# Graph attention with its column factor moved from the mask into the values: wide bounds, scores first, values projected beside strip 0

## The chip, the cores and the metric

The kernel runs on all 8 cores of one Trainium2 chip. Each core computes its own rows of the result (416 of 3328 padded rows) and all of the first layer, and no core waits for another. The metric is the device time of the slowest core in microseconds (us).

## The reference, cut to what matters

```python
def layer0(x, adj):                        # adj is 0/1, 3327 x 3327
    ga = sigmoid(concat([adj @ x, x]) @ Wa.T + ba)
    gb = sigmoid(concat([adj @ x, x]) @ Wb.T + bb)
    h = x @ W_sa
    scores = (h @ a_l)[:, None] + (h @ a_r)[None, :]
    e = where(adj != 0, exp(-leaky_relu(scores, 0.01)), 0)
    attn = e / (sum(e, axis=1, keepdims=True) + 1e-05)
    return sigmoid(ga * (attn @ h) + gb * (adj @ (x @ W_gcnb) + b_gcnb))

h = relu(layernorm(x));  x = x + layer0(h, adj)
h = relu(layernorm(x));  x = x + layer1(h, adj)   # softmax attention over h @ E @ h.T
```

For a row i and a column j the factor exp(-leaky_relu(l_i + r_j)) is the smaller of exp(-(l+r)) and exp(-0.01 (l+r)). The kernel divides it by a factor of the row alone, so that one exponential of 0.99 times the score and one minimum are left for each element.

## The kernel before, in words

Every core has the 3328 rows as T = 26 tiles of 128, and the transposed adjacency as 13 strips of 256 columns (two tiles, u = 0 and 1). A strip is read in 5 chunks of 6, 5, 5, 5, 5 tiles of 128 x 256, numbered k = 0 to 64 over the strips.

**The front.** x is loaded in four parts. VectorE (DVE) makes the layer norm's statistics (`x_stats`, `norm_steps` at L576 to L611, the short steps interleaved with other work), GpSimd (POOL) applies it, TensorE (PE) turns the tiles by pairs (`turn_pair`, L1047), ScalarE (ACT) and DVE split each pair into a high and a low half-precision part. `project` (L1040) multiplies a tile by W_sa and W_gcnb together (512 columns, six matmuls in `split_product`, L219) and `small` (L1036) by the six score and gate columns, twelve matmuls of 6 columns for a pair. ACT writes the high parts of V (values) and Y (the neighbour term) with `vy_high` (L390). DVE writes the low part of Y and the correction of V with `vy_low` (L690), two instructions a tile. Nineteen tiles are projected before the scores are known, seven beside strip 0.

**A chunk.** ACT computes its exponentials, one instruction a tile (`expo`, L431, its scale and bias per tile), into a ring of 3 (`WR`). DVE takes the minimum with a factor of the column, `kgcol`, and multiplies by the adjacency, one instruction a tile (`bound`, L769 to L777), each with a semaphore of its own in both directions. ACT rounds the chunk to half precision (`split_high`, L440), DVE subtracts to get the low part (`split_low`, L657), both into a ring of 4 (`XR`). PE multiplies adjacency by Y (`near`, L1110) and the two parts by V (`attended`, L1125).

**What sets the order.** Each engine runs its own list in order, written out by hand. In iteration k, DVE does `split_low(k-2)` and then `bound(k)`, and ACT does `split_high(k-2)` and then `expo(k)`. `expo(k)` waits for `split_low(k-3)`, and `split_high(k)` waits for PE to finish chunk k-4 (`chunk_done`). A finished strip is read in iteration `SUMS_OUT` (L248): `sums_out` and `mixed` (L784 to L806) for its two tiles, with a tanh of ACT between. `mixed` releases the accumulators for which PE's `near` of a later tile waits (L1116). The three accumulator pairs go round by tile, so PE can be at most three tiles ahead of `mixed`. The strip's end (`strip_end`: residual, statistics, norm) is put between the bounds of the next iterations, one step after each, and what is left of it is drained when k % 5 is 2. The norm (`norm` on ACT, L378) then stands in iteration k % 5 = 3 ahead of that iteration's exponentials. PE turns the new rows after that.

**The end.** PE finishes the last strip, DVE sums its two tiles (L868 to L870), and the second layer runs on the core's own rows.

The line numbers in the profile are those of this kernel:

Of the kernel before, what the change touches and what calls it, by code (L numbers as in the profile page):

```python
# [23 lines left out]
P = 128  # L24
H_SCALE = 16.0
# [4 lines left out]
LN_K = 6.931471805599453  # L30
# [13 lines left out]
GROUPS = [(SA, 256), (GC, 256), (SM, 6), (WT, 256), (ED, 256), (ND, 1)]  # L44
G_SA, G_GC, G_SM, G_WT, G_ED, G_ND = range(6)
EARLY = 3
# [7 lines left out]
def build(nc, N, x, strips, w_all, v_all, out):  # L54
# [15 lines left out]
    with ExitStack() as ctx:  # L70
# [22 lines left out]
        smt = sb("smt", [P, T, 6])  # L93
        rab = sb("rab", [P, T, 2])
        bcol, kgcol, eps_col, nodes = (sb(n, [P, T]) for n in ("bcol", "kgcol", "eps_col", "nodes"))
# [3 lines left out]
        gates, tg = sb("gates", [P, 2, 2]), sb("tg", [P, 2, 2])  # L99
# [57 lines left out]
        srmin, nmx_all, gbk, zmax, zmax_all, zsum, zsum_all, zinv, l1scale, lnp, lnp_hi = map(col, range(11))  # L157
# [6 lines left out]
        acc = [ctx.enter_context(nc.psum_tensor(f"acc{b}", [P, 512], F32)) for b in range(6)]  # L164
# [13 lines left out]
        vy_mm, vy_hi, vy_lo, sm_mm, sm_ok = sem("vy_mm"), sem("vy_hi"), sem("vy_lo"), sem("sm_mm"), sem("sm_ok")  # L178
        nmx_ok, gbk_ok, cols_ok, ycols_ok = sem("nmx_ok"), sem("gbk_ok"), sem("cols_ok"), sem("ycols_ok")
        sl_mm, slb_ok = sem("sl_mm"), sem("slb_ok")  # L180
        g_mm, g_hi, g_lo, nd_ok, ones_ok = sem("g_mm"), sem("g_hi"), sem("g_lo"), sem("nd_ok"), sem("ones_ok")
# [3 lines left out]
        gate_in, gate_out, mix_in, mix_out = sem("gate_in"), sem("gate_out"), sem("mix_in"), sem("mix_out")  # L185
# [28 lines left out]
        def e_count(k):  # L214

            s, a, z = chunk(k)
            return s * T + z
# [22 lines left out]
        V_COUNT = [4, 0, 2, 2, 2, 2] + [1] * (PAIRS - 7) + [0]  # L240
        V_BESIDE = [range(sum(V_COUNT[:p]), sum(V_COUNT[:p + 1])) for p in range(PAIRS)]
        V_FIRST = sum(V_COUNT)
        LATE_HIGH = (7, 8, 9)
        S_GROUPS = -(-T // 4)

        V_SOON = (V_FIRST, V_FIRST + 1, V_FIRST + 3, V_FIRST + 5)

# [9 lines left out]
        def _(sp):  # L257
# [30 lines left out]
            sp.wait_ge(mask_ok, T * NS)  # L288
# [9 lines left out]
        def _(pool):  # L298
# [8 lines left out]
            def load_adj(k):  # L307
                s, a, z = chunk(k)

                if k >= AR:  # L310
                    pool.wait_ge(chunk_done, k - AR + 1)
                    pool.wait_ge(mask_ok, e_count(k - AR))
# [61 lines left out]
        def _(act):  # L374
# [15 lines left out]
            def vy_high(m):  # L390
                act.wait_ge(vy_mm, m + 1)

                nc.scalar.activation(yv[:, m, 0:2, 0:D], acc[m % 4][:, :].rearrange("p (q d) -> p q d", q=2), ACT.Copy, scale=V_SCALE).then_inc(vy_hi, 1)  # L393
# [11 lines left out]
            weight_high(G_SA)  # L405
            weight_high(G_GC)
            turned_high(0)
            weight_high(G_SM)
            turned_high(1)
            for p in range(PAIRS):  # L410

                for m in V_BESIDE[p][:2]:
                    vy_high(m)
                if p + 2 < PAIRS:
                    turned_high(p + 2)
                for m in V_BESIDE[p][2:]:
                    vy_high(m)
                if p in LATE_HIGH:
                    weight_high(EARLY + LATE_HIGH.index(p))
            vy_high(V_SOON[0])  # L420
            act.wait_ge(gbk_ok, 1)
            nc.scalar.activation(kgcol[:, :], smt[:, :, 4], ACT.Exp, bias=gbk, scale=-0.01).then_inc(cols_ok, 1)
            nc.scalar.activation(eps_col[:, :], smt[:, :, 5], ACT.Exp, bias=gbk, scale=0.01).then_inc(cols_ok, 1)
# [16 lines left out]
            def split_high(k):  # L440
                s, a, z = chunk(k)
                act.wait_ge(mask_ok, e_count(k))
# [4 lines left out]
            def gate_tanh(i):  # L447
                act.wait_ge(gate_in, i + 1)
                nc.scalar.activation(tg[:, i % 2, :], gates[:, i % 2, :], ACT.Tanh, scale=0.5).then_inc(gate_out, 1)  # L449

            def mix_tanh(i):
                act.wait_ge(mix_in, i + 1)
                nc.scalar.activation(mix[:, i % 2, :], mix[:, i % 2, :], ACT.Tanh, scale=0.5).then_inc(mix_out, 1)

            act.wait_ge(w_split, len(GROUPS))
            spread(0)
            act.wait_ge(slb_ok, 1)
            expo(0)
            for m in range(V_SOON[1], V_SOON[2]):
                vy_high(m)  # L460
            spread(1)
            expo(1)
            for m in range(V_SOON[2], V_SOON[3]):
                vy_high(m)
            for k in range(2, NK + 4):

                if k - 2 < NK:
                    split_high(k - 2)
                if k == 2:
                    for m in range(V_SOON[3], T):  # L470
                        vy_high(m)

                    act.wait_ge(g_mm, 1)
                    nc.scalar.activation(g_hl[:, 0], acc[5][:, :].rearrange("p (m d) -> p m d", m=KC), ACT.Copy, scale=G_SCALE).then_inc(g_hi, 1)
# [9 lines left out]
                if k < NK:  # L484
                    act.wait_ge(slb_ok, chunk(k)[0] // 2 + 1)
                    expo(k)
                if 2 <= k - 7 < S_GROUPS:
# [9 lines left out]
            for u in range(UT):  # L497
                gate_tanh(UT * s + u)
                mix_tanh(UT * s + u)
# [61 lines left out]
        def _(vec):  # L561
# [13 lines left out]

            def norm_steps(a, z):  # L576
# [4 lines left out]

                def after():
                    vec.wait_ge(dve, count[0])

# [765 lines left out]
```

## Time and profile before

| | us |
|---|---|
| median of 3 runs | 528.06 (527.59 to 531.14) |
| the profiled execution, its own time | 526.44 |
| span of its slowest core, first to last instruction | 524.6 |
| spans of the eight cores | 522.0 to 524.6 |
| mean granted TensorE clock of the cores | 0.941 to 0.954 |

The rows further down are of the slowest core (core 7) where they name none. A row of a timeline gives start, duration, engine, line, operation, output and inputs with their shapes, and behind "x" how many instructions are merged. In brackets stands the idle time before it and who ended it. A duration includes the drain of the instruction. The next one on DVE starts somewhat earlier, so spacings of starts are used for sums.

### The profile page before, as it was taken

The page shows a single profiled execution, that of the slowest core. Times are in us where ns is not written, and L with a number is a line of the kernel's source. Part 1 is how long each engine was busy: PE and PEld are TensorE (multiplying, and loading weights), DVE is VectorE, ACT ScalarE, POOL GpSimd, SP SyncE. Part 2 cuts the span into 40 slices and gives each one's busy share as a digit, 9 for nine tenths or more (in the row PEclk, how much of TensorE's full clock was granted, in tenths as well). Part 3 has the DMA queues.
Part 4 walks back from the last instruction along what each step waited for, and adds up shares of the span by engine and source line. Part 5 has one row for each costly group of instructions (what it writes and reads, how often), then busy time and mean ns, then how long its engine had stood idle before and what let it go on. Part 6 is the DMA issues. An engine that isn't in the chain of part 4 may idle for free.

```text
span 524.6 us, 10645 instructions; the slowest of 8 cores (522.0 to 524.6 us)
## 1 busy us (share of the span) xinstructions
PE 456.0 (87%) x4059; PEld 375.1 (71%) x4059; DVE 466.5 (89%) x1247; ACT 327.0 (62%) x609; POOL 81.1 (15%) x118
## 2 busy tenths in 40 slices
PE   8887999789996799799797979797997979986588
PEld 8554658668785678678585858686886858886465
DVE  2999799999999999989998999999999966898984
ACT  0243598669858686767665676867766632447390
POOL 0164101011120101001010101010100000448300
PEclk9999999979998999979897989999898979999799
DMA  7749003526663645535353645555463310820001
GB/s 189 235 61 126 2 1 51 82 26 81 93 82 65 83 88 77 96 42 78 77 82 66 86 86 76 96 74 99 51 89 61 50 40 22 218 64 2 1 0 34
DMA packets 31443, 38.48 MB, mean 73 GB/s; under 512 B 1920, under 2 KB 22304, under 8 KB 31392
## 3 DMA queue, kind: packets, MB, share of 16 engines
q0 software_dynamic: 9360, 22.16, 31.3%
q1 hardware_dynamic: 21264, 14.69, 10.3%
q10 hardware_dynamic: 768, 0.95, 0.7%
q8 instruction: 32, 0.52, 0.4%
q14 instruction: 19, 0.16, 0.1%
HBM read 56.11 MB, written 3.83 MB: 114 GB/s over the span
## 4 chain that ended last, share of the span: by engine, by line
DVE 63%; PE 20%; ACT 8%; issue 6%; DMA 2%; POOL 0%; DVEq 0%; SPq 0%; ACTq 0%; POOLq 0%
DVE work L776 21%; DVE work L661 12%; PE acc L1134 5%; PE acc L1122 5%; PE acc L1248 3%; PE acc L224 3%; ACT hrow L388 2%; DMA work<-in_w 2%; DVE work L890 2%; DVE work L912 2%; DVE mix L794 2%; ACT work L445 2%; DVE hparts L655 1%; DVE rstd L608 1%; DVE stats L618 1%
## 5 line engine op out<-in xcount | busy, mean ns | idle before, releaser
L1122 PE MATMUL acc<-yv,work 128*128 128x258 f16 x1352 | 180.9, 283 | 35.2 <-DVE mix L805 35.2
L1134 PE MATMUL acc<-yv,work 128*128 128x257 f16 x1352 | 177.7, 281 | 5.5 <-DVE work L661 5.4
L1122 PEld LDWEIGHTS acc<-yv,work 128*128 128x128 f16 x1352 | 134.4, 100 | 60.9 <-DVE mix L805 38.3
L1134 PEld LDWEIGHTS acc<-yv,work 128*128 128x128 f16 x1352 | 135.2, 100 | 28.4 <-DVE work L661 6.3
L776 DVE SCALAR_TENSOR_TENSOR work<-work,kgcol 128x256 f32<-128x256 f32 x338 | 147.9, 479 | 6.1 <-ACT work L437 6.1
L437 ACT ACTIVATE work<-work,bcol 128x256 f32<-128x256 f32 x338 | 141.1, 494 | 2.3 <-DVE work L661 2.0
L661 DVE TENSOR_TENSOR work<-work 128x1280 f16<-128x1280 f32 (+1 forms) x65 | 99.8, 1535 | 12.4 <-ACT work L445 12.4
L445 ACT ACTIVATE work<-work 128x1280 f16<-128x1280 f32 (+1 forms) x65 | 84.7, 1303 | 34.0 <-PE acc L1134 21.2
L315 POOL DMA_DIRECT2D work<-in_strips x65 | 34.9, 538 | 317.9 <-PE acc L1134 160.8
L224 PE MATMUL acc<-whi,ht 128*128 128x512 f16 (+3 forms) x224 | 40.8, 273 | 5.1 <-DVE ht L644 3.3
L387 ACT ACTIVATE hparts<-xin,shift,rstd 128x256 f16<-128x256 f32 x26 | 15.4, 592 | 41.9 <-DVE shift L611 41.9
L1248 PE MATMUL acc<-work 128*128 128x257 f16 (+1 forms) x208 | 26.7, 283 | 10.5 <-DVE work L912 9.3
L1248 PEld LDWEIGHTS acc<-work 128*128 128x128 f16 (+1 forms) x208 | 19.7, 100 | 16.6 <-DVE work L912 10.2
L224 PEld LDWEIGHTS acc<-whi,ht 128*128 128x128 f16 (+1 forms) x224 | 17.1, 97 | 19.0 <-DVE ht L644 4.3
L393 ACT ACTIVATE yv<-acc 128x512 f16<-128x512 f32 x26 | 15.1, 596 | 19.5 <-PE acc L224 19.3
L224 PE MATMUL acc<-wlo,ht 128*128 128x512 f16 (+3 forms) x112 | 27.0, 272 | 0.0
L363 POOL TENSOR_TENSOR yv<-yv,mask 128x512 f32<-128x512 f32 (+1 forms) x10 | 14.5, 1451 | 54.6 <-ACT yv L532 54.6
L449 ACT ACTIVATE tg<-gates 128x2 f32<-128x2 f32 x26 | 5.3, 203 | 27.4 <-DVE gates L791 27.4
L890 DVE TENSOR_TENSOR work<-work,yv 128x512 f32<-128x512 f32 (+2 forms) x20 | 19.0, 949 | 2.1 <-POOL yv L363 0.9
L330 POOL TENSOR_SCALAR hrow<-work,rstd,shift 128x256 f32<-128x256 f32 x26 | 14.2, 553 | 35.4 <-DVE shift L611 32.8
L532 ACT ACTIVATE yv<-acc 128x512 f32<-128x512 f32 (+2 forms) x22 | 12.4, 577 | 11.3 <-PE acc L1202 11.3
L1061 PE MATMUL acc<-ident 128*128 128x128 f16 x232 | 15.9, 239 | 2.1 <-POOL ident_bf L305 2.1
(152 smaller groups left out, 543.4 us busy)
## 6 DMA issues: line engine op xcount, KB each, us to landing
work<-in_strips POOLq DMA_DIRECT2D x52, 320.0 KB, 5.1
work<-in_strips POOLq DMA_DIRECT2D x13, 384.0 KB, 5.4
xin<-in_x SPq DMA_DIRECT2D x13, 256.0 KB, 4.6
work<-h_rows SPq DMA_DIRECT2D x2, 1536.0 KB, 12.2
h_rows<-hparts SPq DMA_DIRECT2D x13, 128.0 KB, 2.6
work<-in_x SPq DMA_DIRECT2D x2, 768.0 KB, 14.5
work<-in_x SPq DMA_DIRECT2D x1, 1280.0 KB, 16.1
h_rows<-whi SPq DMA_DIRECT2D x7, 128.0 KB, 3.4
```

What stands on the lines that cost most here:

```text
L224: mm = nc.tensor.matmul(psum, a, c, start=(n == 0), stop=(n == len(terms) - 1))
L315: pool.dma_start(a_ring[:, k % AR, 0:z - a, :], strips[s, :, a:z, :]).then_inc(adj_ready[k % AR], 16)
L387: nc.scalar.activation(hparts[:, n % 4, 0, :], src, ACT.Relu, bias=shift[:, n:n + 1], scale=rstd[:, n:n + 1]).then_inc(hi_ok, 1)
L437: nc.scalar.activation(w_ring[:, k % WR, j - a, :], slb[:, s * SW:(s + 1) * SW], ACT.Exp, bias=bcol[:, j:j + 1], scale=-0.99).then_inc(exp ...
L445: nc.scalar.activation(x_ring[:, k % XR, 0, 0:z - a], w_ring[:, k % WR, 0:z - a], ACT.Copy, scale=KEEP).then_inc(part_hi, 1)
L661: v.tensor_tensor(x_ring[:, k % XR, 1, 0:z - a], w_ring[:, k % WR, 0:z - a], x_ring[:, k % XR, 0, 0:z - a], ALU.subtract).then_inc(part_lo, 1)
L776: v.scalar_tensor_tensor(out=w, in0=w, scalar=kgcol[:, j:j + 1], in1=a_ring[:, k % AR, j - a, :], op0=ALU.min, op1=ALU.mult).then_inc(mask ...
L890: v.tensor_tensor(top, top, sc[h][:, a:z], ALU.max).then_inc(mx_ok, 1)
L1061: nc.tensor.transpose(idle_bank[:, 0:P], ident16[:, :], ident16[:, :])
L1122: nc.tensor.matmul(bank_a(i)[:, 0:D + 2], a_ring[:, k % AR, j - a, c], yv[:, j, (Y_HI, Y_LO)[q], :], start=(j == 0 and q == 0), stop=(j == ...
L1134: mm = nc.tensor.matmul(bank_w(i)[:, 0:D + 1], x_ring[:, k % XR, q, j - a, c], yv[:, j, (V_HI, V_CROSS)[q], 0:D + 1], start=(j == 0 and q ...
L1248: mm = nc.tensor.matmul(acc[i][0:w, 0:D + 1], p_hl[:, q, t, i * P:i * P + w], rows[:, t, q, 0:D + 1], start=(t == 0 and q == 0), stop=(t = ...
```

## The change

What it does:

- The factor of the column goes out of the mask and into V: `ghat` (one value a row of V) multiplies V in PSUM (`v_scale`, two instructions a pair of tiles) and stands in V's column of ones. The minimum in `bound` is now with the constant `TOP`. One instruction covers a whole chunk, or two tiles where steps of a strip's end are put between. One semaphore is left for a chunk (`mask_ok`).
- The front projects only Y with the six small columns (262 columns, one pair of tiles at a time). V is projected beside strip 0 (`project_v`) through three PSUM banks. All V has to be there before PE's first `attended`, which now comes after `near` of both tiles of strip 0.
- Y's and V's low parts are made by pairs of tiles (512 elements). ACT copies the small columns out (`smraw`).
- The inverse root takes 8 short steps for 10, and a strip's mean and variance come from `bn_aggr`.
- The gates' tanh reads the accumulator itself, two instructions a tile. The two tiles of a strip go through the sums side by side. The last strip's two tiles also go together.

```diff
-GROUPS = [(SA, 256), (GC, 256), (SM, 6), (WT, 256), (ED, 256), (ND, 1)]
-EARLY = 3
+GROUPS = [(GC, 256), (SM, 6), (SA, 256), (WT, 256), (ED, 256), (ND, 1)]
+EARLY = 2
...
+        V_BANKS = [acc[2], acc[3], acc[1]]
+        V_AT = {0: range(0, 3), 1: range(3, 6), 2: range(6, 10), 3: range(10, 13)}
...
+            def y_high(p):
+                act.wait_ge(y_mm, p + 1)
+                nc.scalar.activation(yv[:, 2 * p:2 * p + 2, Y_HI, 0:D], y_banks(p)[:, :, 0:D], ACT.Copy, scale=V_SCALE).then_inc(y_hi, 1)
+                nc.scalar.activation(smraw[:, 2 * p:2 * p + 2, :], y_banks(p)[:, :, D:D + 6], ACT.Copy, scale=V_SCALE).then_inc(y_hi, 1)
+            def v_high(p):
+                act.wait_ge(v_scaled, 2 * (p + 1))
+                nc.scalar.activation(yv[:, 2 * p:2 * p + 2, V_HI, 0:D], v_bank(p), ACT.Copy, scale=V_SCALE).then_inc(v_hi, 1)
...
             def gate_tanh(i):
-                act.wait_ge(gate_in, i + 1)
-                nc.scalar.activation(tg[:, i % 2, :], gates[:, i % 2, :], ACT.Tanh, scale=0.5).then_inc(gate_out, 1)
+                for n in range(2):
+                    nc.scalar.activation(tg[:, i % 2, n:n + 1], bank_a(i)[:, D + n:D + n + 1], ACT.Tanh, bias=rab[:, i, n:n + 1],
+                                         scale=half_sm[:, :]).then_inc(gate_out, 1)
...
+                if k in V_AT:
+                    for p in V_AT[k]:
+                        v_high(p)
+                if k == max(V_AT):
+                    act.wait_ge(g_mm, 1)
+                    act.wait_ge(v_lo, PAIRS)
+                    nc.scalar.activation(g_hl[:, 0], ...).then_inc(g_hi, 1)
...
+            def y_low(p):
+                vec.wait_ge(y_hi, 2 * (p + 1))
+                v.scalar_tensor_tensor(out=yv[:, 2 * p:2 * p + 2, Y_LO, 0:D], in0=y_banks(p)[:, :, 0:D], scalar=V_SCALE,
+                                       in1=yv[:, 2 * p:2 * p + 2, Y_HI, 0:D], op0=ALU.mult, op1=ALU.subtract).then_inc(y_lo, 1)
+            def v_scale(p):
+                vec.wait_ge(v_mm, p + 1)
+                for u in range(UT):
+                    v.tensor_scalar(v_bank(p)[:, u], v_bank(p)[:, u], ghat[:, 2 * p + u:2 * p + u + 1], None, ALU.mult).then_inc(v_scaled, 1)
+            def v_cross(p):
+                vec.wait_ge(v_hi, p + 1)
+                v.scalar_tensor_tensor(out=yv[:, 2 * p:2 * p + 2, V_CROSS, 0:D], in0=yv[:, 2 * p:2 * p + 2, V_HI, 0:D],
+                                       scalar=-(CROSS - 1.0), in1=v_bank(p), op0=ALU.mult, op1=ALU.add).then_inc(v_lo, 1)
...
-                for j in range(a, z):
-                    vec.wait_ge(exp_ok, s * T + j + 1)
-                    w = w_ring[:, k % WR, j - a, :]
-                    v.scalar_tensor_tensor(out=w, in0=w, scalar=kgcol[:, j:j + 1], in1=a_ring[:, k % AR, j - a, :],
-                                           op0=ALU.min, op1=ALU.mult).then_inc(mask_ok, 1)
-                    next(between, None)
+                width = z - a if between is None else 2
+                for b in range(a, z, width):
+                    c = min(b + width, z)
+                    vec.wait_ge(exp_ok, s * T + c)
+                    w = w_ring[:, k % WR, b - a:c - a]
+                    ins = v.scalar_tensor_tensor(out=w, in0=w, scalar=TOP, in1=a_ring[:, k % AR, b - a:c - a],
+                                                 op0=ALU.min, op1=ALU.mult)
+                    if c == z:
+                        ins.then_inc(mask_ok, 1)
+                    if between is not None:
+                        next(between, None)
...
+            def strip_sums(s):
+                for i in strip_tiles(s):
+                    denominators(i)          # one sum and one reciprocal, the first of them waited for
+                for i in strip_tiles(s):
+                    after()
+                    gated(i)                 # waits for the tanh; mix and den[2]
+                after()
+                for i in strip_tiles(s):
+                    doubled(i)               # mix * tanh + mix
+                after()
+                for i in strip_tiles(s):
+                    mixed(i)                 # + attended sum * den[2], then_inc(mix_in)
...
+            v_scale(0)
+            v_scale(1)
+            ending, live = iter(()), False
+            for k in range(NK + 5):
+                if k in SUMS_OUT:
+                    strip_sums(SUMS_OUT[k])
+                    ending, live = strip_end(SUMS_OUT[k]), True
+                if 2 <= k < NK + 2:
+                    split_low(k - 2)
+                    if k not in SUMS_OUT:
+                        next(ending, None)
+                if k < NK:
+                    bound(k, ending if live and k not in SUMS_OUT else None)
+                if k in V_AT:
+                    for p in V_AT[k]:
+                        if p + 2 < PAIRS:
+                            v_scale(p + 2)
+                        v_cross(p)
+                if k == 0:
+                    gate_columns()           # five short instructions
+                if k == max(V_AT):
+                    vec.wait_ge(g_hi, 1)
+                    v.scalar_tensor_tensor(out=g_hl[:, 1], ...).then_inc(g_lo, 1)
...
+            def project_y(p):
+                pe.wait_ge(xt_lo, p + 1)
+                if p >= 2:
+                    pe.wait_ge(y_lo, p - 1)
+                for u in range(UT):
+                    mm = split_product(y_banks(p)[:, u, 0:D + 6], turned(2 * p + u), wcols(GC, D + 6))
+                mm.then_inc(y_mm, 1)
+            def project_v(p):
+                pe.wait_ge(y_lo, PAIRS - 1 if p < 2 else PAIRS)
+                if p >= 3:
+                    pe.wait_ge(v_lo, p - 2)
+                for u in range(UT):
+                    mm = split_product(v_bank(p)[:, u], turned(2 * p + u), wcols(SA, D))
+                mm.then_inc(v_mm, 1)
...
+            for m in range(KC):
+                mm = split_product(acc[5][:, m * D:(m + 1) * D], wcols(ED + m * P, P), wcols(ED, D))
+            mm.then_inc(g_mm, 1)
+            pe.wait_ge(ycols_ok, 2)
+            for k in range(CPS):
                 near(k, 0)
+                project_v(2 * k + 3)
+                project_v(2 * k + 4)
             for k in range(CPS):
                 near(k, 1)
-                if k == 0:
-                    pe.wait_ge(g_lo, 1)
+            pe.wait_ge(g_lo, 1)
+            pe.wait_ge(vcols_ok, 3)
+            for k in range(CPS):
                 for u in range(UT):
                     attended(k, u)
```

## Rows read from the trace of the kernel before

**Rows 1.** The page, part 1: busy time of each engine.

```profile
PE 456.0 (87%) x4059; PEld 375.1 (71%) x4059; DVE 466.5 (89%) x1247; ACT 327.0 (62%) x609; POOL 81.1 (15%) x118
```

**Rows 2.** The windows: stretch, length, busy us of PE, PEld, DVE, ACT, POOL, clock, DMA.

```profile
275.00:305.00 30.00, 26.43 (x221) 22.12 (x219) 27.09 (x76) 20.14 (x41) 2.64 (x5) 0.89 0.50 77
```

**Rows 3.** The waits: engine, line, whom for, us in total, times, longest.

```profile
PE acc L1122 <- DVE mix L805: 35.2, 11, 4.1
```

**Rows 4.** The timeline of DVE, one strip of about 28.5 us.

```profile
301.93 2.07 DVE L776 SCALAR_TENSOR_TENSOR work<-work,kgcol 128x256 f32<-128x256 f32 x5 [0.56 <-ACT work L437]
...
308.64 0.22 DVE L791 SCALAR_TENSOR_TENSOR gates<-acc,unsc,rab 128x2 f32<-128x2 f32 x1
...
317.22 1.49 DVE L661 TENSOR_TENSOR work<-work 128x1280 f16<-128x1280 f32 x1 [0.72 <-ACT work L445]
330.48 1.67 DVE L776 SCALAR_TENSOR_TENSOR work<-work,kgcol 128x256 f32<-128x256 f32 x4 [0.56 <-ACT work L437]
```

**Rows 5.** The timeline of PE: places where a strip's sums release it.

```profile
136.78 1.50 PE L1122 MATMUL acc<-yv,work 128*128 128x258 f16 x12 [1.05 <-DVE mix L805]
...
311.61 2.76 PE L1122 MATMUL acc<-yv,work 128*128 128x258 f16 x12 [3.53 <-DVE mix L805]
...
340.16 1.51 PE L1122 MATMUL acc<-yv,work 128*128 128x258 f16 x12 [3.56 <-DVE mix L805]
...
367.89 1.65 PE L1122 MATMUL acc<-yv,work 128*128 128x258 f16 x12 [4.13 <-DVE mix L805]
...
425.26 2.76 PE L1122 MATMUL acc<-yv,work 128*128 128x258 f16 x12 [3.57 <-DVE mix L805]
```

**Rows 6.** The timeline of ACT in the same strip.

```profile
299.34 0.60 ACT L387 ACTIVATE hparts<-xin,shift,rstd 128x256 f16<-128x256 f32 x1 [3.60 <-DVE shift L611]
...
301.32 2.09 ACT L437 ACTIVATE work<-work,bcol 128x256 f32<-128x256 f32 x5
...
315.92 1.27 ACT L445 ACTIVATE work<-work 128x1280 f16<-128x1280 f32 x1 [2.74 <-PE acc L1134]
```

**Rows 7.** The groups of DVE by form: count, busy us, mean ns of one.

```profile
L776 DVE SCALAR_TENSOR_TENSOR work<-work,kgcol 128x256 f32<-128x256 f32 x338 | 147.9, 479 | 6.1 <-ACT work L437 6.1
L661 DVE TENSOR_TENSOR work<-work 128x1280 f16<-128x1280 f32 x52 | 77.1, 1483 | 12.4 <-ACT work L445 12.4
...
L794 DVE SCALAR_TENSOR_TENSOR mix<-acc,unsc,vecs 128x256 f32<-128x256 f32 x26 | 12.3, 473 | 0.0
...
L804 DVE TENSOR_SCALAR mix<-mix,tg 128x256 f32<-128x256 f32 x26 | 8.9, 344 | 0.0
L644 DVE SCALAR_TENSOR_TENSOR ht<-turn,ht 128x512 f16<-128x512 f32 x13 | 8.9, 682 | 0.0
```

**Rows 8.** The timeline of DVE from the last front norm to the first sums.

```profile
47.48 0.17 DVE L611 SCALAR_TENSOR_TENSOR shift<-mean,rstd 128x10 f32<-128x10 f32 x1
...
66.17 2.46 DVE L776 SCALAR_TENSOR_TENSOR work<-work,kgcol 128x256 f32<-128x256 f32 x6
...
101.67 0.20 DVE L791 SCALAR_TENSOR_TENSOR gates<-acc,unsc,rab 128x2 f32<-128x2 f32 x1
```

**Rows 9.** The chain that ended last: one pair of tiles on PE.

```profile
48.10 1.58 PE acc L224 x18
...
50.18 1.58 PE acc L224 x18
```

**Rows 10.** The timeline of ACT: the first exponentials.

```profile
65.53 2.50 ACT L437 ACTIVATE work<-work,bcol 128x256 f32<-128x256 f32 x6
```

**Rows 11.** The timeline of PE: the first and the last of twelve 256-column matmuls.

```profile
60.31 0.27 PE L224 MATMUL acc<-whi 128*128 128x256 f16 x1
...
61.51 0.27 PE L224 MATMUL acc<-whi,wlo 128*128 128x256 f16 x1
```

**Rows 12.** The windows of two stretches of the second layer, columns as in rows 2.

```profile
470.00:485.00 15.00, 9.70 (x128) 9.26 (x127) 13.01 (x10) 10.65 (x13) 10.70 (x6) 1.00 0.01 2
485.00:500.00 15.00, 9.34 (x67) 7.11 (x67) 14.00 (x12) 7.04 (x5) 5.45 (x2) 0.77 0.00 1
```

More of the change, by code:

```diff
@@ L212, in bank_w, with y_banks, v_bank @@
             return acc[2 * ((i + 2) % 3) + 1]
[L214 to L217 removed]
+        def y_banks(p):
+            return wide[:, (p % 2) * 1024:(p % 2 + 1) * 1024].rearrange("p (u c) -> p u c", u=UT)
+        def v_bank(p):
+            return V_BANKS[p % 3][:, :].rearrange("p (u d) -> p u d", u=UT)
         def split_product(psum, parts_l, parts_r):
@@ L239, in build @@
         PAIRS = T // 2
[L240 to L243, printed above, removed]
+        LATE_HIGH = (6, 7, 8, 9)
+        V_BANKS = [acc[2], acc[3], acc[1]]
+        V_AT = {0: range(0, 3), 1: range(3, 6), 2: range(6, 10), 3: range(10, 13)}
         S_GROUPS = -(-T // 4)
-        V_SOON = (V_FIRST, V_FIRST + 1, V_FIRST + 3, V_FIRST + 5)
         SUMS_OUT = {(s + 2) * CPS - (2, 1, 1, 0)[min(s, 3)]: s for s in range(NS - 1)}
@@ L496, in _ @@
             s = NS - 1
-            for u in range(UT):
-                gate_tanh(UT * s + u)
-                mix_tanh(UT * s + u)
+            for i in strip_tiles(s):
+                gate_tanh(i)
+            for i in strip_tiles(s):
+                mix_tanh(i)
             def exponent_high(e):
@@ L766, in _, with gate_columns @@
-            v.scalar_tensor_tensor(out=yv[:, :, Y_LO, D:D + 2], in0=sm_ps[:, :, 0:2], scalar=V_SCALE, in1=yv[:, :, Y_HI, D:D + 2],
-                                   op0=ALU.mult, op1=ALU.subtract).then_inc(ycols_ok, 1)
-            def bound(k, between=iter(())):
+            vec.wait_ge(cols_ok, 2)
+            v.tensor_copy(yv[:, :, V_HI, D], ghat[:, :]).then_inc(vcols_ok, 1)
+            v.tensor_scalar(tmp[:, :], ghat[:, :], CROSS, None, ALU.mult).then_inc(vcols_ok, 1)
+            def gate_columns():
+                vec.wait_ge(vcols_ok, 2)
+                v.scalar_tensor_tensor(out=yv[:, :, V_CROSS, D], in0=yv[:, :, V_HI, D], scalar=-(CROSS - 1.0), in1=tmp[:, :],
+                                       op0=ALU.mult, op1=ALU.add).then_inc(vcols_ok, 1)
+                v.tensor_scalar(eps_col[:, :], eps_col[:, :], EPS_ATT, None, ALU.mult).then_inc(cols_ok, 1)
+                vec.wait_ge(v_loaded, 16)
+                for n in range(2):
+                    v.tensor_scalar(rab[:, :, n], smt[:, :, 2 + n], vecs[:, V_BAB - V_BG + n:V_BAB - V_BG + n + 1], 0.5, ALU.add,
+                                    ALU.mult).then_inc(gate_cols, 1)
+                v.tensor_scalar(half_sm[:, :], unsc64[:, G_SM:G_SM + 1], 0.5, None, ALU.mult).then_inc(gate_cols, 1)
+                free(v.reciprocal(inv_sa[:, :], unsc64[:, G_SA:G_SA + 1]))
@@ L838, in _ @@
                                            in1=g_hl[:, 0], op0=ALU.mult, op1=ALU.subtract).then_inc(g_lo, 1)
-                s = k // CPS - 2
-                tiles = [UT * s + u for u in range(UT)]
-                if k in SUMS_OUT:
-                    for i in strip_tiles(SUMS_OUT[k]):
-                        sums_out(i)
-                    for i in strip_tiles(SUMS_OUT[k]):
-                        mixed(i)
-                    ending = strip_end(SUMS_OUT[k])
-                if k - 2 < NK:
-                    split_low(k - 2)
-                if k < NK:
-                    bound(k, iter(()) if k in SUMS_OUT else ending)
                 if k % CPS == 2:
@@ L867, in _ @@
             s = NS - 1
-            for u in range(UT):
-                sums_out(UT * s + u)
-                mixed(UT * s + u)
+            strip_sums(s)
             for u in range(UT):
@@ L1077, in _ @@
                 if p == 0:
-                    pe.wait_ge(w_split, G_GC + 1)
-                for m in V_BESIDE[p]:
-                    project(m)
-                if p == 0:
-                    pe.wait_ge(w_split, G_SM + 1)
-                for t in range(2 * p, 2 * p + 2):
-                    small(t)
+                    pe.wait_ge(w_split, EARLY)
+                project_y(p)
                 if p + 2 < PAIRS:
```

256 lines of the change are left out of this document (120 added, 136 removed).

## The prediction

> **What bounds the kernel now.** I read the page's busy shares first: DVE is busy 89% of the span, PE 87% [rows 1]. Two engines so close to the span mean that neither share settles it, so the windows and the waits come next. In the middle of the strips DVE is busy 27.1 of 30 us and PE 26.4 of 30 at a clock of 0.89 [rows 2], and PE waits 35.2 us in 11 places for the sums that DVE takes out of the accumulators [rows 3]. PE waits for DVE, then, and the timeline of PE shows how often: once a strip, 3.5 to 4.1 us, except at the end of strip 1, where it is only 1.05 [rows 5]. The ten strips between 136.78 and 425.26 take 288.5 us. One of them has a sixth iteration of about 3.5 us, which leaves 28.5 us for a strip [rows 5]. The timeline of DVE in a strip has only two gaps, 0.56 and 0.72 us [rows 4]. The strips are bound by DVE's list, with two short meetings with ACT in it.
>
> One more thing costs time there. After PE's wait the twelve matmuls take 2.76 us in place of 1.51: they ran at 1.2 GHz and not at 2.4. At 340.16 they did not, and the next release came 27.7 us later. After 311.61 they did, and it came 28.55 later [rows 5]. So a strip costs 27.7 us where the clock stays up.
>
> **The strips, part by part.** A bound is 0.397 us from start to start (five in 2.07 less a drain of 0.08) [rows 4]. An instruction of 1280 elements takes 1.48 with its drain, 1.40 from start to start, one of 512 takes 0.60, and 256 elements more cost 0.27 [rows 7]. So a wide bound of five tiles costs 1.40 for 1.98 and one of six 1.67 for 2.38. In pairs, five tiles cost 0.60 + 0.60 + 0.33 = 1.53. A strip has one of six and two of five wide and two in pairs: 7.5 us for 26 x 0.397 = 10.3, which is 2.8 less. The norm goes from 17 to 12 short steps, about 0.15 each by estimate from the 0.17 of one [rows 8], so 0.7 less. The sums have six instructions a tile for eight. The two wide ones from the accumulator and the final one keep 0.40 each, the product with the gate goes from 0.27 to 0.40 because it now has two tensor inputs [rows 7], and the total stays at 3.9 for 4.0. But the first tile's `mixed` now stands behind both tiles' other steps. PE was released 2.97 us after the sums began (308.64 to 311.61) [rows 4, 5], and will be 3.6 us after.
>
> DVE thus loses 3.5 us of work a strip. Not all of it comes through, because a wide bound waits for the last exponential of its chunk and not for the first. I follow one strip from the end of its norm (t = 0, 299.3 on the old clock). ACT norms two tiles until 2.0 and then needs 2.1 for five exponentials [rows 6]. Before, the bound began 0.6 into them, at 2.6, and ended at 4.6 [rows 4]. Now it begins at 4.15 and ends at 5.55, later than before although it is shorter. Then come the low parts of the new rows (1.34), a split (1.40), the next bound (1.40, its exponentials are ready) and the sums at 9.7. PE is released at 13.25 and does chunk 0's second tile in 2.65 at full clock. ACT waits for exactly that before it rounds the next chunk, as in the old strip (311.61 to 315.92) [rows 5, 6], and is done at 17.1. DVE's other work ends at 16.6 (sums 3.9, split 1.4, bound 1.67), so it waits. From 17.1: split 1.40, bound in pairs with four steps of the strip's end 2.9, split 1.67, bound in pairs with three short steps 2.0, seven steps of the norm that follow one another at 0.2, 1.4. That ends at 26.5, for 27.7 before, where the same sum gives 27.75.
>
> The slow clock enters differently. Before, DVE had about 0.9 us in hand at the place where ACT waits for PE (it was ready at 17.1 and ACT's part came at 16.2), and only a loss beyond that lengthened the strip: 28.5 less 27.7 says a mean loss of 1.7. Now there is nothing in hand. PE's wait becomes 26.5 less 23.4 of its own work, 3.05 us, for 3.57, so I take half the loss, 0.9. Its bounds are 0 and 1.7. A strip then takes 27.4 (26.5 to 28.2). Ten strips save 11 us (3 to 20). Strip 1 can save no more than the 1.05 that PE waits there [rows 5]. The end of the last strip costs 1.2 more, between 0 and 2, because its first tile no longer goes ahead: 3.6 for a single tile's 2.1 by the steps above, less the shorter norm.
>
> **The front.** PE's cycle for a pair falls from 2.08 [rows 9] to 1.8: twelve matmuls at 0.11 [rows 11] and 0.5 for the turns. DVE has, for each pair, 0.60 for four times 0.33. That and the shorter norms bring the last norm of the front (47.48) [rows 8] to about 42.4. But PE has eight pairs left then instead of seven, 15.5 us with one stall, and the chain of the small columns (ACT's copy 0.75, Y's low part 0.6, the scaled columns, a spread and the minimum) takes 4 us more. The exponentials start near 62.0 for 65.53 [rows 10]: 3.5 us earlier (bounds 1 and 6).
>
> From there to the first sums it was 36.1 us (65.53 to 101.67) [rows 8, 10]. What changes:
> - The first bound waits for all six exponentials, 2.45 us, for 0.64 [rows 8, 10]: +1.8.
> - DVE's work on V. Before, seven tiles were left, 0.66 each: 4.6. Now 11 pairs are scaled there (two are done while DVE waits) and 13 crossed. Scaling is two instructions of 256 elements in PSUM. The trace has none with its output in PSUM. The nearest are 0.27 from start to start with both ends in SBUF and 0.40 with an input in PSUM (344 and 473 ns with the drain) [rows 7]. I take 0.40: 11 x 0.80 + 13 x 0.60 = 16.6, so +12.0 (9 to 14).
> - Three banks carry V. `v_scale(p+2)` needs the projection into the bank that `v_cross(p-1)`, the instruction just ahead of it in DVE's list, sets free. So DVE waits for a whole projection: 0.08 of drain, 0.06, 1.30 for twelve matmuls and 0.2 until the result is seen, 1.65 us. At the first pair of each iteration the bound hides it. It stays at p = 1, 2, 4, 5, 7, 8 and 9, seven times: +11.5. Behind DVE ACT has nothing urgent, but PE's first `attended` needs all of V.
> - 42 bounds in eight chunks: 16.7 before, 6 x 1.40 + 2 x 1.67 = 11.7 now: -5.0.
> - The gate columns 0.6, and after all of V the wait for ACT's copy of G, its rounding of a chunk and five exponentials in a row: +1.8.
>
> That is 22.7 more (bounds 17 and 27), less the 3.5: the first sums come 19.2 us later. PE does not hold them up: its `attended` of strip 0 takes 11.5 us from where all of V is there, and DVE has 15 us of chunks then.
>
> The Trainium skill ("VectorE: DVE Perf Modes", section "Why PSUM operands drop a tier") says that a PSUM operand holds fp32 instructions at one element a cycle, which the faster SBUF mode does not need. It agrees with the 0.27 and 0.40 of [rows 7]. By it, too, V's scaling would be at the upper of the two ends; at the lower one the front would cost 2.9 us less.
>
> **The sum.** 526.44 is the profiled execution's own time, 1.8 above its span. 526.4 + 19.2 (front) - 1.0 (strip 1) - 11.0 (ten strips) + 1.2 (end of the last strip) = 534.8, that is 8.4 more. The median of the runs is 528.06, 1.6 above the profiled execution, so I predict 536.5.
>
> **The rivals.**
> - *A: the clock stays up in the strips.* For it: waits shorter than before, and at 136.78, after 1.05 us, the matmuls took 1.50 [rows 5]. Against it: 3.05 is nearer to 3.53, where they took 2.76. Then ten strips save 20 and the time is 527.5, not slower than before.
> - *B: DVE's work is what counts in the strips.* This ends on the other side. Place: the bound behind the norm. If ACT had its exponentials ready there, and had them at the other meeting, each strip would save all 3.5 us of DVE's work, 35 in all, 24 more than above: 512.5. It decides from where ACT is a chunk ahead of DVE at the norm. For it: ACT is busy only 20 of 30 us [rows 2]. Against it: its list has the norm ahead of the exponentials, and it waited 3.60 us there for the norm [rows 6].
> - *C: PE runs slowly beside strip 0.* PE works about 1.9 of every 2.9 us there. In the second layer 9.34 busy of 15 us came with a clock of 0.77, but 9.70 of 15 with 1.00 [rows 12]. If each of the seven waited projections took 2.6 and not 1.3, that is 9 us more: 545.5. The Trainium skill ("TensorE: Matmul & The Clock Gate", section "A second HAM failure mode: psum-queue depth-cycling") tells of just this, groups of matmuls with short pauses for banks between them whose clock goes up and down. By it C would be the case to expect. By the rows it is one of two.
> - *D: the three banks do not stall DVE,* for a reason that I do not see. Then 11.5 us less: 525.0.
> - That the change does not do what it says (a wide bound as dear as five): +2.3 a strip, so 560. I give it next to nothing.
>
> **How the numbers follow.** Forecast 0.44, with a range of its own from 531 to 542. A 0.19, B 0.13, C 0.16, D 0.06, the rest 0.02. A measurement of this kernel can tell about 1%, 5.3 us, from no change: faster is below 522.8, slower above 533.3. Faster is B and a little of D: 0.14. The same is A, most of D and a share of 0.07 of the forecast: 0.31. Slower is the rest of the forecast and C: 0.55. The range for 8 times in 10 goes from 520, which leaves out B, to 547, which takes in C.
>
> **What would show it.** In the profile of the changed kernel: exponentials from 62 us; seven waits of DVE's scaling for PE, 1.6 us each; PE's first `attended` near 106 and the first sums near 121. In a strip: a wait of 2 us of the wide bound behind the norm, and one of 0.5 us or more of the split behind PE's release. PE's wait for `mixed` near 3 us, with matmuls of chunk 0 at 1.2 GHz in some strips, and releases 27.4 us apart. The prediction is wrong if the first sums come before 113 (the ring or V's cost), or if the strips take under 26.5 or over 28.5.

## The result and the profile after

The changed kernel takes 552.09 us (median of 4 runs, 551.61 to 552.89), the kernel before 528.01 beside it (527.59 to 531.14). The ratio is 1.0444, with an interval from 1.0424 to 1.0463: slower, as forecast, but by 24.1 us (23.5 by the ratio) where 8.4 were forecast, and outside the range of 520 to 547. The profiled execution took 552.0 us with a span of 550.2 on core 7. That is 25.6 us more in span and in time than the profiled execution of before, and these 25.6 us are what has to be placed. Two executions further down, one of experiment 1 (550.02 us) and one of experiment 4 (548.18), had the four cores of one die at a granted clock of 0.86 to 0.89 and are left out of the times given there.

The page, part 1, of the changed kernel (busy us, share of the span, instructions), and the granted clock from part 2:

```profile
PE 465.2 (85%) x4059; PEld 391.0 (71%) x4059; DVE 433.7 (79%) x905; ACT 335.8 (61%) x648; POOL 82.5 (15%) x118
...
PEclk9987998798999999999989897989798979999699
```

Against [rows 1], DVE has 32.8 us less to do and the span is 25.6 us longer. So the work did go away, and DVE's idle time grew by both together, 58.4 us. The waits of the changed kernel (for whom, us in total, times, longest) say where that idle time lies:

```profile
PE acc L1193 <- DVE mix L868: 31.9, 11, 3.3
...
DVE work L700 <- ACT work L444: 28.2, 12, 5.0
...
DVE work L828 <- ACT work L436: 25.0, 13, 2.5
...
DVE acc L739 <- PE acc L230: 14.7, 8, 2.9
...
PE acc L230 <- DVE yv L744: 13.0, 8, 2.7
```

PE waits almost as long for the sums as before [rows 3]. DVE, which had short gaps only [rows 4], now waits 28.2 us in its splits for ACT's high part, 25.0 us in its bounds for the exponentials (line 828 is the bound) and 14.7 us in the scaling of V for PE (line 739). The time that was taken off DVE's list has become waits for other engines, and more with it.

**The front.** The first exponentials (ACT) and the first sums (DVE), in the timelines of the two engines:

```profile
64.78 2.49 ACT L436 ACTIVATE work<-work,bcol 128x256 f32<-128x256 f32 x6
```

```profile
127.17 0.27 DVE L848 TENSOR_SCALAR den<-acc,eps_col,inv_sa 128x1 f32<-128x1 f32 x1
```

The exponentials come 0.75 us earlier than before [rows 10], not 3.5. The first sums come 25.5 us later than the 101.67 of [rows 8], where 19.2 were forecast. Between them stand the waits of V's scaling, in the timeline of DVE:

```profile
72.64 0.88 DVE L739 TENSOR_SCALAR acc<-acc,ghat 128x256 f32<-128x256 f32 x2 [1.66 <-PE acc L230]
73.44 0.68 DVE L744 SCALAR_TENSOR_TENSOR yv<-yv,acc 128x512 f16<-128x512 f16 x1
...
75.77 0.88 DVE L739 TENSOR_SCALAR acc<-acc,ghat 128x256 f32<-128x256 f32 x2 [1.66 <-PE acc L230]
...
84.18 0.88 DVE L739 TENSOR_SCALAR acc<-acc,ghat 128x256 f32<-128x256 f32 x2 [2.82 <-PE acc L230]
...
95.76 0.88 DVE L739 TENSOR_SCALAR acc<-acc,ghat 128x256 f32<-128x256 f32 x2 [1.81 <-PE acc L230]
...
100.13 0.88 DVE L739 TENSOR_SCALAR acc<-acc,ghat 128x256 f32<-128x256 f32 x2 [2.90 <-PE acc L230]
```

There are seven such waits (1.66, 1.66, 2.82, 1.66, 1.81, 2.90 and 1.98 us, 14.5 together), as forecast, and 1.66 is the forecast size. Ahead of the 2.82 and the 2.90 the projection runs at the slow clock. Ahead of the 1.81 only its last matmuls do, and ahead of the 1.98 it runs at full speed but begins late, behind slow matmuls of strip 0. The timeline of PE ahead of the wait of 2.82:

```profile
81.50 0.29 PE L230 MATMUL acc<-whi,ht 128*128 128x256 f16 x1 [2.65 <-DVE yv L744]
81.61 0.40 PE L230 MATMUL acc<-wlo,ht 128*128 128x256 f16 x1
81.80 0.63 PE L230 MATMUL acc<-whi,ht 128*128 128x256 f16 x2
...
83.93 1.26 PE L1193 MATMUL acc<-yv,work 128*128 128x258 f16 x5
```

PE waits 2.65 us for a bank. The first two of the twelve matmuls behind it start 0.11 us apart, as those of [rows 11] do, and from the third on they start 0.21 apart, at 1.2 GHz. The windows give a granted clock of 0.79 from 78 to 86 us and 0.58 from 94 to 102 (PE, PEld, DVE, ACT, POOL busy; clock; DMA):

```profile
78.00:86.00 8.00, 5.30 (x32) 3.66 (x31) 4.83 (x8) 4.93 (x9) 0.00 (x0) 0.79 0.00 0
...
94.00:102.00 8.00, 6.25 (x34) 4.40 (x35) 2.94 (x6) 4.35 (x8) 0.00 (x0) 0.58 0.01 2
```

Why the exponentials start 2.8 us later than the forecast 62.0 stands a little earlier in the timeline of PE:

```profile
42.84 1.11 PE L1148 MATMUL acc<-ident,amax 128*128 128x128 f32 x4 [5.82 <-DVE amax L678]
43.75 0.43 PE L230 MATMUL acc<-whi,ht 128*128 128x262 f16 x1
...
47.22 0.41 PE L230 MATMUL acc<-whi,ht 128*128 128x262 f16 x1
```

PE reaches the transposes of the late weights' maxima before DVE has found them, waits 5.82 us and works at 1.2 GHz until about 47. This wait is not in the forecast. The last norm of the front does come when it was forecast (its last step starts at 42.56 for 42.4), and the chain behind the last pair is as long as forecast (3.8 us for 4). It is the stretch between, with the last eight pairs, that takes 18.4 us for 15.5: 0.9 for the transposes of the maxima at 1.2 GHz, 1.7 for the first pair at 1.2 GHz, whose matmuls and turns take 3.5 us where the others take 1.8, and 0.3 more.

**The strips.** The releases of PE by a strip's sums, in the timeline of PE:

```profile
218.64 1.50 PE L1193 MATMUL acc<-yv,work 128*128 128x258 f16 x12 [2.11 <-DVE mix L868]
```

```profile
245.54 2.76 PE L1193 MATMUL acc<-yv,work 128*128 128x258 f16 x12 [3.29 <-DVE mix L868]
...
274.04 2.76 PE L1193 MATMUL acc<-yv,work 128*128 128x258 f16 x12 [3.29 <-DVE mix L868]
...
303.46 2.76 PE L1193 MATMUL acc<-yv,work 128*128 128x258 f16 x12 [3.13 <-DVE mix L868]
```

After a wait of 2.11 us the matmuls take 1.50 us and the next release comes 26.9 us later. After 3.29 they take 2.76, at 1.2 GHz, and the next comes 28.5 or 29.4 us later. The seven strips from 245.54 to the last release at 447.95 take 28.9 each. Before, the seven strips to 425.26 took 28.8: nothing is gained there. Behind the release, the bound behind the norm, in the timeline of DVE:

```profile
338.75 1.49 DVE L700 TENSOR_TENSOR work<-work 128x1280 f16<-128x1280 f32 x1 [3.34 <-ACT work L444]
...
352.24 1.49 DVE L828 SCALAR_TENSOR_TENSOR work<-work 128x1280 f32<-128x1280 f32 x1 [2.16 <-ACT work L436]
...
360.88 0.88 DVE L868 SCALAR_TENSOR_TENSOR mix<-acc,den,mix 128x256 f32<-128x256 f32 x2
...
367.30 1.49 DVE L700 TENSOR_TENSOR work<-work 128x1280 f16<-128x1280 f32 x1 [2.48 <-ACT work L444]
```

Both forecast waits are there: 2.16 us of the wide bound for the exponentials, and 3.34 and 2.48 of the split for ACT (0.5 or more was forecast), which itself waits for PE's slow chunk.

By place, of 25.6 us: 25.2 come ahead of the first release (133.43 for 108.25), 0.7 in strip 1 (29.2 for 28.5), -3.2 in the ten strips (285.3 for 288.5) and 2.9 from the last release to the end (102.25 for 99.3).

### The profile page after: what moved, and what is told of

The parts are those of the page before. It is cut to its first block, busy times and chain, and to the rows that moved or that the text cites. A ratio compares the mean times of both kernels' runs of the same rounds, so it can differ in the third digit from the quotient of the medians.

```text
span 550.2 us, 10385 instructions; the slowest of 8 cores (542.8 to 550.2 us)
## 1 busy us (share of the span) xinstructions
PE 465.2 (85%) x4059; PEld 391.0 (71%) x4059; DVE 433.7 (79%) x905; ACT 335.8 (61%) x648; POOL 82.5 (15%) x118
## 4 chain that ended last, share of the span: by engine, by line
DVE 48%; PE 23%; issue 13%; ACT 11%; DMA 3%; POOL 0%; SPq 0%; DVEq 0%; ACTq 0%; POOLq 0%
DVE work L828 14%; PE acc L1193 8%; PE acc L1205 6%; ACT work L436 6%; PE acc L230 4%; PE acc L1321 3%; DMA work<-in_x 3%; DVE work L700 3%; DVE mix L862 2%; ACT hrow L392 2%; DVE work L965 2%; DVE work L987 2%; DVE hparts L694 1%; DVE ht L683 1%; DVE xin L892 1%
## 5 line engine op out<-in xcount | busy, mean ns | idle before, releaser
L1193 PE MATMUL acc<-yv,work 128*128 128x258 f16 x1352 | 183.9, 286 | 31.9 <-DVE mix L868 31.9
L828 DVE SCALAR_TENSOR_TENSOR work<-work 128x512 f32<-128x512 f32 (+3 forms) x117 | 108.1, 927 | 25.0 <-ACT work L436 25.0
L700 DVE TENSOR_TENSOR work<-work 128x1280 f16<-128x1280 f32 (+1 forms) x65 | 99.9, 1537 | 28.3 <-ACT work L444 28.2
L230 PE MATMUL acc<-whi,ht 128*128 128x256 f16 (+2 forms) x224 | 47.0, 296 | 16.9 <-DVE yv L744 13.0
L230 PEld LDWEIGHTS acc<-whi,ht 128*128 128x128 f16 (+1 forms) x224 | 23.5, 105 | 25.0 <-issue 15.9
L1321 PE MATMUL acc<-work 128*128 128x257 f16 (+1 forms) x208 | 27.3, 287 | 10.5 <-DVE work L987 9.3
L391 ACT ACTIVATE hparts<-xin,shift,rstd 128x256 f16<-128x256 f32 x26 | 15.5, 595 | 29.7 <-DVE shift L650 29.7
L230 PE MATMUL acc<-wlo,ht 128*128 128x256 f16 (+2 forms) x112 | 33.0, 295 | 0.0
L461 ACT ACTIVATE mix<-mix 128x256 f32<-128x256 f32 x26 | 10.5, 418 | 25.2 <-DVE mix L868 25.2
L739 DVE TENSOR_SCALAR acc<-acc,ghat 128x256 f32<-128x256 f32 x26 | 11.4, 486 | 14.7 <-PE acc L230 14.7
```

What stands on the lines that cost most here:

```text
L230: mm = nc.tensor.matmul(psum, a, c, start=(n == 0), stop=(n == len(terms) - 1))
L391: nc.scalar.activation(hparts[:, n % 4, 0, :], src, ACT.Relu, bias=shift[:, n:n + 1], scale=rstd[:, n:n + 1]).then_inc(hi_ok, 1)
L700: v.tensor_tensor(x_ring[:, k % XR, 1, 0:z - a], w_ring[:, k % WR, 0:z - a], x_ring[:, k % XR, 0, 0:z - a], ALU.subtract).then_inc(part_lo, 1)
L828: ins = v.scalar_tensor_tensor(out=w, in0=w, scalar=TOP, in1=a_ring[:, k % AR, b - a:c - a], op0=ALU.min, op1=ALU.mult)
L1193: nc.tensor.matmul(bank_a(i)[:, 0:D + 2], a_ring[:, k % AR, j - a, c], yv[:, j, (Y_HI, Y_LO)[q], :], start=(j == 0 and q == 0), stop=(j == ...
L1321: mm = nc.tensor.matmul(acc[i][0:w, 0:D + 1], p_hl[:, q, t, i * P:i * P + w], rows[:, t, q, 0:D + 1], start=(t == 0 and q == 0), stop=(t = ...
```

## The experiments

Times of the runs below are beside runs of the kernel before on the same chip, where it had a median of 530.18 us. The changed kernel was not run again there, so it is compared by its ratio, 1.0444.

**1. A fourth bank for V.** The bank `tr[0]` is free once the first spread has been copied, and joins the ring.

```
-return V_BANKS[p % 3][:, :].rearrange("p (u d) -> p u d", u=UT)
+return V_BANKS[p % 4][:, :].rearrange("p (u d) -> p u d", u=UT)
...
-V_BANKS = [acc[2], acc[3], acc[1]]
+V_BANKS = [acc[2], acc[3], acc[1], tr[0]]
...
-if p >= 3:
-    pe.wait_ge(v_lo, p - 2)
+if p == 3:
+    pe.wait_ge(slb_ok, 1)
+if p >= 4:
+    pe.wait_ge(v_lo, p - 3)
```

> The V accumulators ring over four banks instead of three. Theory (the seven waits of v_scale for PE come from the ring of three banks: each projection starts only when the cross part two pairs back is done): the waits of 1.66 us for a fast projection and 2.8 to 2.9 us for one at 1.2 GHz mostly go, 14.7 us in all, and the rest of the kernel only starts earlier: 11 to 15 us faster than the changed kernel (537 to 541 us). Rival (VectorE's own work on V is the whole cost, and the waits would be filled by others, for the exponentials or the bounds): within 2 us of the changed kernel.

Measured: 541.84 us, ratio 1.0245 (1.0199 to 1.0292), so about 10.5 us (2.0%) less than the changed kernel, a little under the expected 11 to 15. The waits of DVE's scaling sum to 4.4 us for 14.7. The two longest that are left, in its timeline:

```profile
89.75 0.88 DVE L739 TENSOR_SCALAR acc<-acc,ghat 128x256 f32<-128x256 f32 x2 [1.02 <-PE acc L230]
...
93.09 0.88 DVE L739 TENSOR_SCALAR turn<-turn,ghat 128x256 f32<-128x256 f32 x2 [1.87 <-PE turn L230]
```

The release at 162.64 comes at 152.11, 10.5 us earlier, and the strips behind it take the same as in the changed kernel (28.5 and 29.4 in turn). So the ring of three is the cause of the waits, they are worth 10 us, and nothing behind them takes that back. The rival, that the work on V is the whole cost and other waits would fill the place, falls.

**2. TensorE kept at work in its wait, in the changed kernel.** From strip 5 on, matmuls that add zeros to the open accumulator stand ahead of the wait for the sums (`zero16` is a new tile of zeros; its making is left out below).

```
+if a == 0 and u == 1 and s >= 5:
+    for _ in range(50):
+        nc.tensor.matmul(bank_w(i - 1)[:, 0:P], zero16[:, 0:1].broadcast_to([P, P]), ident16[:, :], start=False, stop=False)
 if a == 0 and i >= 3:
     pe.wait_ge(mix_in, i - 2)
```

> The changed kernel with 50 matmuls of 128 columns that add zeros, put ahead of TensorE's wait for the sums at the change of strips, from strip 5 on. Theory (with VectorE bound strips what is lost is the slow clock after TensorE's wait of 3.2 us: 28.6 to 29.4 us a strip where a strip without it takes 26.9): the seven releases behind it come 27 us apart, and the kernel is 11 to 15 us faster than the changed kernel. Rival (the slow clock delays only TensorE, and VectorE's own row of work sets the strip): releases 28.7 apart as before, within 2 us. Third case: the fillers outlast the wait and each strip gets up to 1 us longer.

Measured: 536.9 us, ratio 1.0149 (1.0104 to 1.0193), some 15.6 us less than the changed kernel, at or just over the upper end of what was expected. Its timeline of PE (line 1192 is the filler; in the first line 38 of one strip's 50):

```profile
299.80 2.28 PE L1192 MATMUL acc<-ident,zero 128*128 128x128 f16 x38
302.56 1.50 PE L1198 MATMUL acc<-yv,work 128*128 128x258 f16 x12 [0.47 <-DVE mix L870]
```

```profile
248.82 1.50 PE L1198 MATMUL acc<-yv,work 128*128 128x258 f16 x12 [0.36 <-DVE mix L870]
...
275.69 1.50 PE L1198 MATMUL acc<-yv,work 128*128 128x258 f16 x12 [0.47 <-DVE mix L870]
```

Every group behind the fillers takes 1.50 us, the granted clock is 1.00 from 245 to 437 us, and all seven periods are 26.87 or 26.88. DVE's wait in the split for ACT falls with them, in total and in a strip (the wait, and the timeline of DVE):

```profile
DVE work L702 <- ACT work L446: 14.3, 12, 2.5
```

```profile
306.78 1.49 DVE L702 TENSOR_TENSOR work<-work 128x1280 f16<-128x1280 f32 x1 [0.82 <-ACT work L446]
```

What is gone is the slow clock, and half of the 28.2 us of DVE's wait with it. The slow clock cost 2.04 us a strip in these seven. How it reaches the strip can be read here too. In the changed kernel this wait is 3.34 and 2.48 us, 2.52 and 1.66 above the 0.82, and the two strips in which they lie (29.41 and 28.56 from release to release) are 2.54 and 1.69 above 26.87. Nothing of what DVE waits longer is made up later.

**3. The same in the kernel before,** with 58 fillers.

> The kernel before with 58 such matmuls (128 columns, adding zeros) ahead of TensorE's wait at the change of strips, from strip 5 on. Theory (the kernel before loses the same clock behind a wait of 3.55 us, some of it covered because its strips have more of VectorE's work): each of seven strips falls from 28.6 to about 27.5, 7 to 10 us faster than the kernel before. Rival A of the prediction (the kernel before loses nothing by the clock, the change does): within 2 us of the kernel before.

Measured: 518.46 us, ratio 0.9791 (0.9741 to 0.9841): 11 us faster than the kernel before (8 to 14, for 7 to 10 expected), the only kernel of this study that beats it, and one without the change. Of the 11 us, 7.5 lie in the ten strips and 1.6 behind the last release by the profiles of the two slowest cores; the rest is not placed. The case that the text above calls rival A of the prediction, that the kernel before loses nothing by the clock, is another than the prediction's, and it falls. Its timeline of PE:

```profile
254.97 1.50 PE L1127 MATMUL acc<-yv,work 128*128 128x258 f16 x12 [0.90 <-DVE mix L807]
...
282.71 1.50 PE L1127 MATMUL acc<-yv,work 128*128 128x258 f16 x12 [0.90 <-DVE mix L807]
```

The periods are 27.74 or 27.75, for a mean of 28.8 before. So the kernel before loses to the clock too, 1.08 us a strip, but only half as much as the changed one. The time that DVE has in hand shows at the place of the 0.82 above, in the timelines of ACT and of DVE:

```profile
313.38 1.27 ACT L447 ACTIVATE work<-work 128x1280 f16<-128x1280 f32 x1 [1.36 <-DVE work L778]
```

```profile
315.25 1.48 DVE L663 TENSOR_TENSOR work<-work 128x1280 f16<-128x1280 f32 x1
```

ACT is done with the chunk at 314.65, and DVE comes for it at 315.25 without a wait. It has 0.6 us in hand where the changed kernel already waits 0.82. Runs 2 and 3 together compare the change with the clock out of it: 26.87 for 27.74, 0.87 us a strip, and over the whole kernel 1.0149 to 0.9791, still 3.7% slower.

**4. The bound behind the norm in pairs again.** The text on record calls the chunk "k % 6 = 3" and speaks of one bound of six; a strip has five chunks, so the condition is on k % 5, and that chunk has five tiles, in pieces of two, two and one.

```
-width = z - a if between is None else 2
+width = z - a if between is None and k % CPS != 3 else 2
```

> In the changed kernel the bound of the chunk behind the norm (k % 6 = 3) is taken in three pieces of two rows again, not in one of six. Theory (one wide bound waits for the last of the chunk's six exponentials, 2.16 us behind the norm, where a narrow one starts with the first two): the wait falls to about 1 us and the strip is 0.5 to 1.0 us shorter, 5 to 11 us over eleven strips. Rival (that wait lies beside the time that VectorE loses to TensorE's slow clock anyway, and comes back as a longer wait for the next split): within 2 us of the changed kernel, the wait for the split longer by as much.

Measured: 535.35 us, ratio 1.0132 (1.0075 to 1.0189), about 16 us less than the changed kernel, above the 5 to 11 expected, though it gives DVE 26 instructions and 2.8 us of work more. The waits of this run:

```profile
PE acc L1193 <- DVE mix L868: 22.3, 11, 2.4
...
DVE work L700 <- ACT work L444: 20.8, 12, 4.2
...
DVE work L828 <- ACT work L436: 11.6, 13, 1.3
```

And its timeline of PE:

```profile
242.90 1.50 PE L1193 MATMUL acc<-yv,work 128*128 128x258 f16 x12 [2.34 <-DVE mix L868]
...
268.85 2.00 PE L1193 MATMUL acc<-yv,work 128*128 128x258 f16 x12 [2.34 <-DVE mix L868]
...
296.46 2.29 PE L1193 MATMUL acc<-yv,work 128*128 128x258 f16 x12 [2.35 <-DVE mix L868]
```

The wait of the bounds falls by 13.4 us, 1.2 a strip. A strip at full clock takes 25.95 us for 26.88: the 0.93 of the narrower bound. With PE's wait at 2.34 and no longer 3.29, four of the nine periods without a sixth iteration stay at 25.6 to 25.95; the others are 27.4 to 27.6 and not up to 29.4. That the shorter wait is why the clock stays up more often is likely and was not tried apart from the bound. The eight strips from 216.96 to 432.62 take 215.7 us; the eight of the changed kernel from 218.64 to 447.95 take 229.3. Of these 13.6 us, 7.4 are eight times 0.93 and the rest, 6.2, is clock that was no longer lost. The rival, that the wait comes back in the next split, falls: that wait is shorter too.

The periods from release to release, side by side (us; differences of starts in the timelines of PE):

| kernel | full clock | mean of the last seven |
|---|---|---|
| before | 27.7 | 28.8 |
| before, with fillers | 27.74 | 27.74 |
| changed | 26.9 | 28.9 |
| changed, with fillers | 26.87 | 26.87 |
| changed, narrow bound behind the norm | 25.95 | 27.1 |

**Not tried:** the four edits together, which might or might not beat the kernel before; maxima of the late weights transposed one pair later; fillers beside V's projections; V without its scaling; the last strip's sums tile by tile. What these would settle stays open, as said below.

## Why the prediction was wrong

The direction was right, and the size was not: 25.6 us in the profile for 8.4. The terms, one by one.

**Front, +19.2 forecast, 25.5 measured to the first sums.** The mechanism stands: seven waits of a three-bank ring, shown by the timeline and by the fourth bank, which took 10 us off. Two terms failed.
- "The exponentials start near 62.0": they start at 64.78, 2.8 later. The sum had "15.5 with one stall" for the last eight pairs and no wait for the late weights' maxima; the trace shows 5.82 us of it, and behind it 2.6 of the 2.9 us by which this stretch is too long, in the transposes and one pair at 1.2 GHz. That the wait causes the slow matmuls was read from the trace and not tried.
- Seven ring stalls, +11.5: 14.5. Two of the seven stand behind a projection at 1.2 GHz and are 1.2 us longer each, and two more lose 0.5 between them to slow matmuls. That is a third of rival C, which had all seven slow and 9 us. Each stalled projection was sized at the full clock; the trace of after shows waits of PE of 1.65 to 2.65 us there, and a granted clock of 0.58 from 94 to 102 us and 0.79 from 78 to 86. The Trainium skill ("TensorE: Matmul & The Clock Gate", section "A second HAM failure mode: psum-queue depth-cycling") tells of the clock going up and down in a loop round PSUM banks, there in bf16 with 512 columns. The trace agrees in that the clock goes down and up again in this loop. The 0.06 and 0.2 in the forecast's 1.65 stand on no row, and only their total, 1.66, is borne out.

The work on V itself was sized well: two scalings are 0.80 from start to start (72.64 to 73.44), the forecast 0.40 each. Whether this work costs what was said on the path was not tried alone. Rival D is out.

**Ten strips, -11.0 forecast, -3.2 measured.** Three numbers of the step can be told apart, since the fillers give both kernels' strips nearly without loss (they begin at strip 5, and one group ahead of them is slow in either kernel).
- The strips at full clock: forecast 27.7 to 26.5, so 12 us saved. At full clock ten strips of before take 280.95 (140.49 to 421.44 with fillers) and of after about 271.0 (158.96 to 430.00 on core 1 with fillers, 10 periods): 9.9 saved. The walk through the strip held from the wide bound to the release (forecast 9.1, measured 9.18, 352.24 to 361.42); the 0.37 that it is short lies in the rest.
- The loss of before: forecast 8 (28.5 less 27.7, ten times), measured 7.5. Right.
- "So I take half the loss, 0.9", 9 us: measured 14.3 (285.3 less 271.0). **This is the step that failed most.** The argument ahead of it was right: before, DVE had some time in hand at ACT's wait for PE, now it has none, and the whole slow stretch is paid. But the shorter wait of PE (forecast 3.05, measured 3.1 to 3.3) did not spare half of it, and no row of before said that it would: the rows had one wait of 3.56 with a fast group and none near 3.0. The bound of that term, 1.7 a strip, was nearer to the truth than the value taken. With full loss the strips would have saved 3, just what they did, but that is partly luck: 12 saved at full clock was 2.1 too much, and a loss of 17 would have been 2.7 too much.

The trace of before could have warned of this. The prediction reads PE's wait there as 3.5 to 4.1 us in every strip but strip 1. Three more are outside that, 1.00 us at 195.75 and these two, both nearer to the forecast 3.05 than any of [rows 5], and both with a slow group behind them, in the timeline of PE:

```profile
253.16 2.76 PE L1122 MATMUL acc<-yv,work 128*128 128x258 f16 x12 [3.33 <-DVE mix L805]
...
396.47 2.76 PE L1122 MATMUL acc<-yv,work 128*128 128x258 f16 x12 [3.31 <-DVE mix L805]
```

The prediction named strips over 28.5 us as a sign of being wrong. The last seven, at 28.9, are over it.

Rival A (clock stays up) is out: in the changed strips it falls in most, and run 2 shows what A would have given. Rival B named the right place, the bound behind the norm, and run 4 shows its price: 0.93 us a strip at full clock, and 0.8 more by the clock. But B's outcome, all 3.5 us of DVE's work saved, did not come near.

**Strip 1, -1.0 forecast, +0.7 measured.** The step looked only at the wait at the end of strip 1 (1.05 before [rows 5], 2.73 now). PE also waits 4.01 us for a split just ahead of the strip's start and works at 1.2 GHz there:

```profile
132.57 1.05 PE L1205 MATMUL acc<-yv,work 128*128 128x257 f16 x5 [4.01 <-DVE work L700]
```

The kernel before did the same (5.20 us of wait, then five matmuls in 1.25), so this alone does not explain the 1.7 us, and their cause stays open.

**The end, +1.2 forecast, +2.9 measured.** From the last release to the last `mixed` it is 25.1 us for 23.4. Sums of both tiles at once cost 3.6 for a tile's 2.1, the forecast 1.5 of it. With fillers in both kernels the end differs by 1.8 (99.5 and 97.7), so by these cores another 1.1 of the 2.9 is the slow clock behind the last release. What remains past the last sums is not explained.

Together: 6.0 in the front, 1.7 in strip 1, 7.8 in the ten strips and 1.7 at the end, 17.2 in all, which is 25.6 less 8.4. More than half of it (3 in the ring, 5.3 in the strips, 1.1 at the end) is one mistake, the slow clock behind a wait of PE taken too lightly wherever it appeared.

## What to carry to other kernels

A wait of TensorE can cost more than its length: what counts is what runs slowly behind it and who waits for that. Before work is taken off the engine that TensorE waits for, look whether that engine has time in hand at the next meeting, for this is what covers the slow clock. A wide instruction that replaces several narrow ones also waits for the last of its inputs: keep it narrow at the one place where its producer has just been held up, and widen it elsewhere. And when a stage moves work into a ring of banks, write the ring's cycle out: if the instruction ahead of the consumer is the one that frees the bank, the whole producer stands in the open.

## What the hardware showed that was not expected

Fifty matmuls that add zeros, about 60 ns each (38 in 2.28 us), in a wait of 3.3 us, and 58 in waits of 3.3 to 4.1 us in the kernel before, kept the granted clock at 1.00, which is 2.4 GHz, in every strip in which they stood, and this made the kernel before 2% faster although TensorE had more to do. A wait of 2.34 us was followed by a full-speed group in some strips (1.50 us for twelve matmuls) and by a partly slow one in others (2.00, 2.29), or by one slow throughout (2.76 at 351.66), and one of 3.28 on core 1 of the changed kernel by a fast group (272.74, period 26.88), so that the length of one wait alone does not say which it will be.
